# A four-layer graph network: layer 1's two maps as one matrix, inverse degrees by DMA, and the build's sums in five lumps

### What does this kernel compute?

```
x = LN(x + x@Wres + bres + relu((x + A x)@W1 + b1)@W2 + b2)      # layer 0; A x: sum over edges
h = x + (A x)/deg                                                # layer 1, first half
h = relu((h@W1a.T + b1a)@W1b.T + b1b)                            # no function between the two maps
h2 = h + (A h)/deg                                               # layer 1, second half
x = LN(x + relu((h2@W2a.T + b2a)@W2b.T + b2b))
x = LN(x + four steps of xc += 0.1*tanh(xc@(W - W.T - 0.1 I).T + N(xc@Wphi.T) + bias))
x = LN(x + relu(A(x@W + b) + sum over edges of (edge_feats@We + be)))
```

### What does the change do?

Before the rounds, TensorE multiplies W1a and W1b into one matrix, W2a and W2b into another, and folds the first bias of each into the second. Rounds 1 and 2 then have no first product and no ScalarE copy between two products. The inverse degrees are written to DRAM as one row and read back, repeated over the 128 partitions, by two DMAs once the one-hots are all made; `spread_degrees` is left to a path for other inputs that does not run here. In the build, the 50 matmuls that were dealt out over units 1 to 14 of a pair stand in five lumps of ten, ahead of units 1, 4, 7, 10 and 13.

```diff
@@ SyncE @@
                 sp.sem_inc(stg_free, 2)
+                sp.wait_ge(deg_ok, 1)
+                sp.dma_start(inv_row.rearrange("c t -> t c"), inv_n[:, :],
+                             allow_slow_non_contiguous=True).then_inc(inv_out, 16)
                 with sp.Fori(0, PAIRS) as q:
...
+                sp.wait_ge(inv_out, 16)
+                sp.wait_ge(hots_ok, STEPS * PAIRS)
+                row = inv_row.rearrange("c t -> (c t)").rearrange("(o n) -> o n", o=1)
+                full = NC // GRP
+                sp.dma_start(inv_deg[:, 0:full, 0:GCOL],
+                             row[:, 0:full * GCOL].rearrange("o (g n) -> o g n", n=GCOL).to_broadcast([D, full, GCOL])).then_inc(inv_in, 16)
+                sp.dma_start(inv_deg[:, full, 0:NODES - full * GCOL],
+                             row[:, full * GCOL:].to_broadcast([D, NODES - full * GCOL])).then_inc(inv_in, 16)
                 sp.wait_ge(sum0_out, PAIRS + 1)
@@ VectorE, before the build @@
             dve.wait_ge(wt_ps, len(WT))
             for i, k in enumerate(WT):
...
-                    link(v.tensor_copy(WT[k][:, :], src))
+                    v.tensor_copy(WT[k][:, :], src).then_inc(wt_copied, 1)
...
+            dve.wait_ge(fold_ps, 1)
+            for i in range(2):
+                v.tensor_copy(L1_W[i][:, :], ps[:, 5, i * D:i * D + D])
+            ins = v.tensor_tensor(brow[:, 2:4, :], brow[:, 2:4, :],
+                                  ps[0:NP, 5, 2 * D:4 * D].rearrange("p (i f) -> p i f", f=D), ALU.add)
+            ins.then_inc(wt_ok, 1)
+            dve.wait_ge(wt_ok, 1)
@@ VectorE, first_sum @@
                 if r in (1, 2):
-                    dve.wait_ge(rep_ok, g + 1)
+                    if general:
+                        dve.wait_ge(rep_ok, g + 1)
+                    else:
+                        dve.wait_ge(inv_in, 32)
@@ ScalarE @@
-                    if r < 3:
+                    if r == 0:
                         relu_bias(q)
-                    if r == 0 and not general:
-                        take_degrees(g)
@@ TensorE, before the build @@
             for i, k in enumerate(WT):
-                t.transpose(ps[:, 4 + i // 4, (i % 4) * D:(i % 4) * D + D], raw_w[:, i, :], ident[:, :]).then_inc(wt_ps, 1)
+                t.transpose(ps[:, 4, i * D:i * D + D], raw_w[:, RAW.index(k), :], ident[:, :]).then_inc(wt_ps, 1)
+            pe.wait_ge(wt_copied, 3)
+            for i in range(2):
+                wb = WT[("L1_W1b", "L1_W2b")[i]]
+                t.matmul(ps[:, 5, i * D:i * D + D], raw_w[:, i, :], wb[:, :], start=True, stop=True)
+                ins = t.matmul(ps[0:NP, 5, 2 * D + i * D:3 * D + i * D], bcol[:, 1 + i:2 + i].to_broadcast([D, NP]),
+                               wb[:, :], start=True, stop=True)
+            ins.then_inc(fold_ps, 1)
@@ TensorE, product1: rounds 1 and 2 @@
+                if layer_of(r) == 1:
+                    return
@@ TensorE, product2 @@
-                if r < 3:
+                if r == 0:
                     pe.wait_ge(t2_ready, q + 1)
+                if r in (1, 2, 7):
+                    pe.wait_ge(t1_ready, q + 1)
...
-                        terms = [(T2[q % 2][:, cols], WT["L1_W1b" if r == 1 else "L1_W2b"])]
+                        terms = [(T1[q % 2][:, cols], L1_W[r - 1])]
@@ TensorE, the build @@
-                            if u:
-                                a, z = ((u - 1 + d) * NC // (UNITS - 1) for d in (0, 1))
-                                sum_counts(q - 1, counts, range(a, z))
+                            if u % SLOTS3 == 1:
+                                k0 = KCH * (u // SLOTS3)
+                                sum_counts(q - 1, counts, range(k0, k0 + KCH))
@@ TensorE, round 0 @@
-                    spread_degrees(g - 1)
                     product2(g - 1)
...
-                spread_degrees(GROUPS - 1)
```

More of the change, by code:

```diff
@@ L98, in build_program @@
         weight_mats = nc.dram_tensor("weight_mats", (PAIRS, 128, NC * 2 * NP), F32).ap()
+        inv_row = nc.dram_tensor("inv_row", (NC, NP), F32).ap()
         table = nc.dram_tensor("edge_table", (EP, 3), F32).ap()
@@ L123, in build_program @@
         Wn = {k: sb("sb_" + k, [D, D]) for k in ("L0_W1", "L0_W2", "L0_Wres", "L3_W")}
-        WT = {k: sb("sbT_" + k, [D, D]) for k in ("L1_W1a", "L1_W1b", "L1_W2a", "L1_W2b", "L2_W", "L2_Wphi")}
+        WT = {k: sb("sbT_" + k, [D, D]) for k in ("L1_W1b", "L1_W2b", "L2_W", "L2_Wphi")}
+        RAW = ("L1_W1a", "L1_W2a") + tuple(WT)
+        L1_W = [sb(f"L1_W{i + 1}", [D, D]) for i in range(2)]
         W8 = sb("W8", [FE, D])
@@ L182, in build_program @@
         w1h = at(70656, NP, [NC + 1, SLOTS], F16)
-        raw_w = at(108280, D, [6, D])
+        raw_w = at(108280, D, [len(RAW), D])
         here = at(88000, 128, [ORDERED], I32)
@@ L268, in build_program @@
         wt_ok = sem("wt_ok")
+        wt_copied = sem("wt_copied")
+        fold_ps = sem("fold_ps")
+        inv_out = sem("inv_out")
+        inv_in = sem("inv_in")
         deg_ok = sem("deg_ok")
@@ L540, in _ @@
             for i, k in enumerate(WT):
-                src = ps[:, 4 + i // 4, (i % 4) * D:(i % 4) * D + D]
+                src = ps[:, 4, i * D:i * D + D]
                 if k == "L2_W":
-                    link(v.tensor_tensor(WT[k][:, :], src, raw_w[:, i, :], ALU.subtract))
+                    link(v.tensor_tensor(WT[k][:, :], src, raw_w[:, RAW.index(k), :], ALU.subtract))
                     link(v.scalar_tensor_tensor(WT[k][:, :], ident[:, :], -GAMMA, WT[k][:, :], ALU.mult, ALU.add))
                 else:
-                    link(v.tensor_copy(WT[k][:, :], src))
+                    v.tensor_copy(WT[k][:, :], src).then_inc(wt_copied, 1)
             v.tensor_copy(eights[:, :].rearrange("p (c f) -> p c f", f=FE),
@@ L553, in _ @@
             link(v.tensor_tensor(brow[:, 0, :], brow[:, 0, :], brow[:, 1, :], ALU.add))
-            v.memset(stats[:, :, :, :], 0.0).then_inc(wt_ok, 1)
-            dve.wait_ge(wt_ok, 1)
+            link(v.memset(stats[:, :, :, :], 0.0))
             ins = v.memset(l1_max, 0.0)
@@ L559, in _ @@
             for i, k in enumerate(("L1_W1a", "L1_W1b", "L1_W2a", "L1_W2b")):
-                v.tensor_reduce(l1_max[:, i:i + 1], WT[k][:, :], AX, ALU.max, apply_absolute_value=True)
+                v.tensor_reduce(l1_max[:, i:i + 1], raw_w[:, RAW.index(k), :], AX, ALU.max, apply_absolute_value=True)
             v.tensor_reduce(l1_max[:, 4:5], bcol[:, 1:3], AX, ALU.max, apply_absolute_value=True)
             link(v.tensor_reduce(l1_max[0:1, 5:6], brow[0:1, 2, :], AX, ALU.max, apply_absolute_value=True))
+            dve.wait_ge(fold_ps, 1)
[5 more added lines that the diff above has]
+            dve.wait_ge(wt_ok, 1)
             link(v.tensor_reduce(flags[:, 3:4], l1_max, AX, ALU.max))
@@ L875, in _ @@
                 act.dma_start(t[:, :], w[k]).then_inc(w_in, 16)
-            for i, k in enumerate(WT):
+            for i, k in enumerate(RAW):
                 act.dma_start(raw_w[:, i, :], w[k]).then_inc(w_in, 16)
@@ L911, in relu_bias @@
                     act.wait_ge(s2_done, q - 1)
-                s.activation(T2[q % 2][:, 0:n], ps[:, 2 + q % 2, 0:n], ACT.Relu if r == 0 else ACT.Identity,
-                             bias=bcol[:, r:r + 1]).then_inc(t2_ready, 1)
+                s.activation(T2[q % 2][:, 0:n], ps[:, 2 + q % 2, 0:n], ACT.Relu,
+                             bias=bcol[:, 0:1]).then_inc(t2_ready, 1)
             def columns(q):
@@ L1045, in product1 @@
                 bank = 2 + q % 2
-                if q >= 2:
-                    if r <= 2 or q - 2 < 3 * GROUPS:
+                if r == 0:
+                    if q >= 2:
                         pe.wait_ge(t2_ready, q - 1)
-                    elif q - 2 < 7 * GROUPS:
-                        pe.wait_ge(s2_read, q - 1)
-                if r < 3:
-                    if r or general:
+                    if general:
                         pe.wait_ge(t1_ready, q + 1)
[L1054 to L1057, removed]
+                    rhs = T1[q % 2][:, 0:n * NP] if general else sum0[:, GCOL * g:GCOL * g + n * NP]
+                    t.matmul(ps[:, bank, 0:n * NP], Wn["L0_W1"][:, :], rhs, start=True, stop=True).then_inc(s1_done, 1)
+                    return
+                if layer_of(r) == 1:
+                    return
+                if q - 2 < 3 * GROUPS:
+                    pe.wait_ge(t2_ready, GROUPS)
+                elif q - 2 < 7 * GROUPS:
+                    pe.wait_ge(s2_read, q - 1)
+                if layer_of(r) == 2:
                     pe.wait_ge(t1_ready, q + 1)
@@ L1076, in product2 @@
                     pe.wait_ge(s2_read, q - 1)
-                if r < 3:
+                if r == 0:
                     pe.wait_ge(t2_ready, q + 1)
+                if r in (1, 2, 7):
+                    pe.wait_ge(t1_ready, q + 1)
                 if r == 7:
-                    pe.wait_ge(t1_ready, q + 1)
                     pe.wait_ge(s8_ok, 1)
@@ L1133, in aggregate @@
```

(2 more changed lines are left out.)

### What did one profiled run look like?

The page is one execution under the profiler, slowest core; times in us unless marked ns, Lnnn a source line. Parts: engine busy times, 40 slices in busy tenths (PEclk is TensorE's granted clock), DMA queues, the critical chain, the costliest instruction groups (busy, mean ns, idle before and its releaser), DMA issues.

```text
span 1206.6 us, 25528 instructions
## 1 busy us (share of the span) xinstructions
PE 1087.2 (90%) x10625; PEld 627.8 (52%) x10625; DVE 544.1 (45%) x1060; ACT 298.0 (25%) x579; POOL 68.9 (6%) x69
## 2 busy tenths in 40 slices
PE   0246899999879999999999999999999999999898
PEld 0135666667665454454455645546454555446454
DVE  4488788888483334542123312223223233543423
ACT  0246788888630010010000000000000001212200
POOL 3811000000000000000000100000000000000000
PEclk9855889899999999999999999999999999999998
DMA  5304376667696476476774997759977599653950
GB/s 190 101 8 185 162 317 278 255 263 317 293 380 265 180 272 260 159 304 247 307 289 163 360 386 293 288 184 359 369 308 272 182 379 380 248 236 127 424 221 30
DMA packets 36462, 308.96 MB, mean 256 GB/s; under 512 B 8848, under 2 KB 11011, under 8 KB 14523
## 3 DMA queue, kind: packets, MB, share of 16 engines
q1 hardware_dynamic: 25470, 297.73, 62.6%
q0 software_dynamic: 8416, 9.50, 2.7%
q10 hardware_dynamic: 2522, 0.98, 0.4%
HBM read 242.89 MB, written 65.24 MB: 255 GB/s over the span
## 4 chain that ended last, share of the span: by engine, by line
PE 83%; DVE 7%; issue 5%; ACT 2%; ACTq 2%; DMA 1%; DVEq 0%; SPq 0%
PE ps L1157 44%; PE ps L1147 15%; PE ps L1268 7%; PE ps L1243 7%; PE ps L1104 4%; PE ps L1060 2%; PE ps L1117 1%; PE ps L1056 1%; DVE arena L639 1%; DMA edge_table<-arena 1%; ACTq L877 1%; DVE arena L705 1%; DVE arena L707 1%; DVE arena L708 1%; ACTq L879 1%
## 5 line engine op out<-in xcount | busy, mean ns | idle before, releaser
L1157 PE MATMUL ps<-arena 125*128 125x500 f32 (+1 forms) x700 | 269.4, 540 | 0.0
L1157 PE MATMUL ps<-arena,parts_even 125*128 125x500 f32 (+1 forms) x700 | 267.7, 538 | 0.0
L1157 PEld LDWEIGHTS ps<-arena 125*128 125x128 f32 x700 | 123.5, 190 | 128.4 <-issue 128.4
L1157 PEld LDWEIGHTS ps<-arena,parts_even 125*128 125x128 f32 x700 | 122.9, 189 | 127.4 <-issue 127.4
L1268 PE MATMUL ps<-arena 64*128 64x52 f16 (+1 forms) x6500 | 124.3, 183 | 27.1 <-DVE arena L639 20.3
L1147 PE MATMUL ps<-arena 125*128 125x500 f16 (+2 forms) x700 | 139.9, 351 | 4.0 <-issue 3.6
L1268 PEld LDWEIGHTS ps<-arena 64*128 64x128 f16 x6500 | 103.7, 96 | 70.9 <-issue 40.6
L933 ACT ACTIVATE arena<-ps 128x400 f16<-128x400 f32 (+1 forms) x195 | 116.4, 597 | 42.0 <-PE ps L1268 35.7
L919 ACT ACTIVATE XT<-ps 128x500 f32<-128x500 f32 (+1 forms) x49 | 26.5, 541 | 397.2 <-PE ps L1117 397.1
L634 DVE TENSOR_TENSOR arena<-arena 128x4224 f16<-128x4224 f16 (+2 forms) x52 | 116.3, 2236 | 0.0
L1243 PE MATMUL ps<-arena,parts_even 125*128 (+1 forms) x650 | 109.8, 295 | 1.4 <-ACT x_buf L941 1.4
(11 more groups left out here) (180 smaller groups left out, 747.7 us busy)
## 6 DMA issues: line engine op xcount, KB each, us to landing
arena<-weight_mats SPq DMA_DIRECT2D x24, 3250.0 KB, 11.5
arena<-weight_mats SPq DMA_DIRECT2D x24, 3000.0 KB, 11.0
arena<-count_mats SPq DMA_DIRECT2D x18, 3125.0 KB, 11.5
weight_mats<-arena SPq DMA_DIRECT2D x13, 3125.0 KB, 14.3
count_mats<-arena SPq DMA_DIRECT2D x13, 1562.5 KB, 5.7
arena<-weight_mats SPq DMA_DIRECT2D x4, 1625.0 KB, 6.5
arena<-weight_mats SPq DMA_DIRECT2D x4, 1500.0 KB, 6.2
arena<-count_mats SPq DMA_DIRECT2D x3, 1562.5 KB, 6.4
```

The source lines that it names most:

```text
L1157: ins = t.matmul(o, xs[:, k, :], rhs, start=(k == 0), stop=(k == NC - 1))
```

### What were the times without the change?

| | |
|---|---|
| time, median of 3 runs | 1208.07 us (1207.32 to 1210.29) |
| profiled execution | 1208.4 us, span 1206.6 us |
| busy: TensorE, VectorE, ScalarE | 1087.2 us (90%), 544.1 us (45%), 298.0 us (25%) |
| chain that ended last, by engine | PE 83%, DVE 7%, issue 5%, ACT 2%, ACTq 2% |
| chain, by line | L1157 44%, L1147 15%, L1268 7%, L1243 7%, L1104 4%, L1060 2%, L1117 1%, L1056 1% |
| the build, by its chain | about 91 us to 328 us |
| 150 to 200 us (build): PE, DVE, ACT busy | 46.56, 43.85, 44.05 us, granted clock 0.93 |
| 328.3 to 362.6 us (round 0): PE, DVE, ACT busy | 27.59, 25.58, 11.73 us |
| 375 to 439 us (within round 1): PE, DVE, ACT busy | 61.65, 21.38, 5.42 us |
| 439 to 451 us (round 1 to 2): PE busy | 11.25 us, granted clock 0.86 |

### Faster or slower?

Run time went down by 2.6%.

The kernel after takes 1177.65 us (median of 4 runs, 1174.85 to 1180.81) where the kernel before takes 1209.18 us (4 runs): a ratio of 0.9736 with a 95% interval of 0.9707 to 0.9765, 31.5 us faster. The forecast had 22 us.

The account below looks back on a forecast made before the run. TensorE bounds layer 1's rounds, ScalarE's cycle round 0, TensorE's twelve units plus VectorE's first one-hot step the build. Savings 13.7 + 4 + 1 + 4 - 1, about 22 us off 1208.07, give 1186 us, between 1176 and 1196.

Parts of the forecast that it names:

- Rounds 1 and 2, forecast 17.7 us: Layer 1's rounds: merged matrix removes TensorE's first map, 13.7 us over 14 groups; two hand-overs between rounds give 4 us.
- The build, forecast 4 us, less 1 us for the start: Build: lumps save TensorE 0.4 us a pair, counted as 4 us over 12 pairs; folding weights costs perhaps 1 us.
- The gain of a pair at full clock: Build, TensorE's first twelve units: seven switches left out, two more matmuls (0.22 us) brought in, 0.4 us a pair.
- 0.1 us per switch: Build: TensorE loses about 0.1 us switching between units and count matmuls; four take 0.54 us between units, 0.44 in a row.
- ScalarE as the limit of the lumped pairs: Build: ScalarE, nearly full, may take back some of the 0.4 us a pair.
- Round 0, forecast 1 us: Round 0: degree products and copies go; they sit in gaps of ScalarE's cycle, only first and last show, about 1 us.
- The start, forecast a loss of 1 us: Start of the kernel: folding the weights costs VectorE perhaps 1 us.
- The way to a slower kernel: Build and start: lumps cost 2 us in 12 pairs, DMA writes and fold delay start; 24 us back, 1212 us; slower 0.02.

### Why was the prediction right in its direction and too small in its size?

**The main cause, stated outright.** The kernel became 31.5 us faster for two reasons. Layer 1's first product is gone from TensorE's path in two rounds: 18.9 us between the two traces, and again 18.9 us with the merged matrices alone. And the build became 15.4 us shorter from its third pair to the last sum. With the five lumps alone the kernel took 1192.16 us against 1207.95 us. The two traces differ by 33.6 us; round 0 gave 0.8 us back.

**What made the build shorter.** Two things together, over ten pairs that went from 170.1 to 156.0 us. First, the pairs themselves are shorter. At full clock a pair takes 15.08 to 15.78 us in place of 16.03. With a stretch at the half clock, 1.2 in place of 2.4 GHz, it takes 16.15 us in place of 17.26. Second, three pairs have such a stretch of 3.4 us in place of eight. An estimate from these lengths: the shorter pairs bring 8 to 10 us and the fewer stretches 4 to 6 us, depending on which is counted first. The stretches are tied to TensorE's wait between pairs. With useless matmuls in the place of that wait, and nothing else changed, no pair had one, and the kernel took 1193.34 us, 14.6 us faster than before. But how many pairs fall to the half clock also changed where nobody touched the build: with the merged matrices alone it was three in ten, and the build was 8 us shorter. So how much of the 4 to 6 us is due to the lumps is not shown. On top of the merged matrices the lumps brought 5 to 7 us (1175.84 against 1181.08 us, both with the degrees by matmul).

**Rounds 1 and 2, forecast 17.7 us: right in the mechanism, 1.2 us short in the sum.** The forecast took 1.08 us per full group for the product, 13.7 us in all, and 4 us for the shorter chain where one round hands over to the next. In the traces a group goes from 13.11 to 11.86 us, so each of the ten ordinary ones is worth 1.25 us: the product and the 0.18 us that TensorE waited for VectorE's sum ahead of it. The hand-over groups gain 3.6 us in the first case (23.34 to 19.75 us) and about 2.7 us in the second, the product of two groups included. Together they make 18.9 us.

**The build, forecast 4 us, less 1 us for the start: the step that failed.** Three terms of it did.

The gain of a pair at full clock was forecast at 0.4 us and measured at 0.95 us (16.03 to 15.08). The forecast took 0.1 us per switch from what a portion of counts loses, and a run with ten portions in place of five bears that out (15.53 us a pair, 0.11 us for each of the four portions added in the twelve units). It left out that the unit between two portions loses too: 0.51 us for 32 matmuls that take 0.44 us in a row. With 0.17 us per switch, seven switches less the 0.22 us for two more matmuls are an estimate of 0.97 us.

The clock had no term. The pair with 16.03 us, from which it reasoned, was one of only two in ten; the others lasted about 17.26 us at a mean clock of 0.90, and this could be read from the trace of the kernel before. TensorE's wait of 1.15 us was read as lost time, and not as what another 1.2 us behind it are tied to.

The next limit was missing. A pair's matrices can be stored only every 15.8 us, since a store takes 14.4 us and SyncE issues the next one 1.3 us after it has landed. So a shorter pair of TensorE pays only while buffers are free: the lumped pairs of 15.08 us came first, those of 15.3 to 15.8 us later. In turn a half-clock pair of 16.15 us costs little where the store sets a pace of 15.8 us anyway. With TensorE's wait filled by useless matmuls both with and without the lumps, the clock is full in both, and the lumps bring only about 1 us: the 50 sums after the last pair begin at 307.00 in place of 308.11 us. VectorE is a second limit close by, busy for 14.7 of the 15.08 us.

**ScalarE as the limit of the lumped pairs: wrong.** The forecast feared that ScalarE, nearly full, would take back part of the gain. Its busy time per pair fell from 14.8 to 13.7 us, because its copies of counts and weights overlap more. What it waits for at a pair's start is the buffer that the store of the pair before last still reads: SyncE released it at 229.08 us, once that store had landed at 229.06 us, and ScalarE had been idle for 1.95 us by then.

**Round 0, forecast 1 us: missed.** The degree products were in TensorE's waits, as the forecast said, and their removal is worth 0.7 us where the clock is full (39.69 us, measured with the sums in ten portions a pair, against 40.39 us). But in the kernel after TensorE runs about 3 us of round 0 at the half clock, and it takes 41.24 us. With the degrees by matmul again the kernel takes 1175.84 us (ratio 0.9717), which cannot be told from the kernel after.

**The start, forecast a loss of 1 us: nothing to see.** The third pair begins at 134.02 us in place of 134.64 us. The fold's copies (0.83 us of VectorE) replace two of the transposed copies and their waits.

**The way to a slower kernel** (lumps that starve ScalarE or hold VectorE by 2 us a pair) did not come. At the half clock a lump takes 2.2 us, and no pair of the kernel after is longer than 16.2 us. (24 us back from 1186 us would also be 1210 us, not 1212.)

On the clock, the Trainium skill says in "TensorE: Matmul & The Clock Gate", Part 1, that the throttled state is the default and that activity releases it. The traces agree in kind: 0.92 granted over the build with the waits, 1.00 with them filled. Part 1 of that page of the Trainium skill also says that where a transition falls depends on the phase of the monitor; no run here tests that, though a share of three pairs in ten in one kernel and eight in another, with the same wait of 1.15 us, leaves room for it.

**What stays open.** Which of the pairs with a wait fall to the half clock. With ten portions a pair (waits of 1.56 us) it was nine in ten, in the kernel before (1.15 us) eight, with the merged matrices alone (1.15 us, the same build code) three, in the kernel after (1.3 to 1.7 us) three. The length of the wait doesn't sort them. So some 8 us of gain or loss in this build, as with the merged matrices, can go with a change that doesn't touch it.

### What carries over to other kernels?

Before a stretch is costed from one period of its loop, cut it into its periods and look at the granted clock of each: a short wait of TensorE that comes back every period can cost about its own length a second time behind it (here 1.2 us behind 1.15 us). Where such a wait can't be removed, a few useless matmuls in its place are a cheap test of what the clock costs, and sometimes a remedy. And when a period gets shorter, ask for the next limit at once (here the store, 0.1 us below what the full clock gives), since it decides how much of the gain from a second source is left.

### What was not expected of the hardware?

- In the two pairs that were cut finely, TensorE fell to the half clock 1.2 to 1.4 us after it resumed from waits of 1.15 us, in pairs in which it was busy for over 90% of the time.
- Nine added matmuls a pair, 108 in all, made the kernel 14.6 us faster, and its four times lay between 1193.26 and 1193.47 us, where those of the kernel before lay between 1205.73 and 1211.08 us.
- Effects of parts didn't add up: merged matrices alone 26.9 us, lumps alone 15.8 us, both together with the degrees 31.5 us. Each of the two alone had three of ten pairs at the half clock in place of eight, and that can be had only once.
- The matrices' store moves 400 GB/s for most of its time. Over two of its last three us a DMA share of 0.06 to 0.08 remains (25 GB/s), about one of the 16 engines, and in the last one nothing moves before it counts as landed at 229.06 us. The next store and the release of the buffer wait for that:

```profile
225.00:226.00 1.00, 0.56 (x44) 0.45 (x36) 1.00 (x2) 0.86 (x3) 0.00 (x0) 1.00 0.94 400
226.00:227.00 1.00, 0.13 (x10) 0.14 (x12) 1.00 (x3) 1.00 (x4) 0.00 (x0) 1.00 0.08 25
227.00:228.00 1.00, 0.92 (x40) 0.80 (x36) 1.00 (x2) 0.26 (x1) 0.00 (x0) 1.00 0.06 25
228.00:229.00 1.00, 1.00 (x28) 0.74 (x27) 1.00 (x1) 0.00 (x0) 0.00 (x0) 1.00 0.00 0
```

These four rows are of the kernel after, in one-microsecond cuts.
